# Moving the entry of a fourth attention: key products earlier, values in banks of their own, residual additions spread over four turns

## The chip, the cores and the metric

The kernel runs on one core of a Trainium2 chip. The metric is device time of one execution in microseconds; the median of several runs is compared. TensorE (PE) does the matrix products, VectorE (DVE), ScalarE (ACT) and GpSimd (POOL) the rest; SyncE (SP) issues transfers.

## The reference

Eight stages follow one another on x of 8 batches x 512 rows x 256 features: four times a gated attention to a context of 8 x 64 rows and a gated feed-forward part, each on the layer-normalised x:

```python
x = x + tanh(g_xattn[i]) * attention_i(layernorm(x), ctx)
x = x + tanh(g_ffn[i])   * ffn_i(layernorm(x))
```

The change sits where the third feed-forward part (`L2_ffn`) passes into the fourth attention (`L3_xattn`). The third feed-forward part is a recurrence over 64 steps of 64 rows, of which the kernel makes 8 batches; its result uses the rows themselves and the last carried state:

```python
c = f * c + i * g                          # per step; f, i sigmoid, g tanh of x@w + c@u + b
h = tanh(x @ wo.T + c_final @ uo.T + bo)   # the ffn's output, added to x with its gate
```

The fourth attention has 16 heads of 16 features, softmax over the 64 context rows of a batch, and an output product; its output is added to x. Behind it comes a routed mixture of 8 experts.

## The kernel before

All of x stays on chip (`x_all`). PSUM has eight banks. Each engine runs one program, written out by hand stage by stage, in the order of its lines, and engines wait for each other by counting semaphores.

`L2_ffn` loops over the batches. `own` collects x @ wo for all batches; the state `cT` and `gates` live at the start of the work area. After the loop PE forms the carried products c_final @ uo (L2297, banks 2 and 3), the same 512 rows for every batch.

What is left of `L2_ffn` per batch b is its tail: a sum of `own` and the carried products (`tail_sum` on DVE for batches 0 and 1, `tail_sum_on_pool` on POOL, L2349, for the others), a tanh on ACT (`tail_tanh`, L2329) and the gated addition to x on DVE (`tail_add`, L2355). The tail is done inside `L3_xattn`, which takes the stage over (`s.handed`).

`L3_xattn` begins with key products (L671, banks 0 and 1), whose copies on ACT (L990) DVE spreads into block-diagonal keys `kbd` (L1233). Then it works in turns n, one batch each, pipelined over three turns and more:

- DVE's `stats(b)` (L1178 to L1184) gives mean and variance of the rows, POOL's `xn_scales(b)` (L1507 to L1512) a power, and ACT's `apply_norm(b)` (L1069) the normalised rows. PE transposes them (`turn_xn`, L695), ACT copies them (`copy_xnT`, L995), PE forms queries (L701), ACT copies those (L1001).
- `scores(n, f)` (L726, two halves f, banks 0 to 3) are reduced by DVE's `maxima(n, f)` (L1270). DVE splits the maxima into bf16 parts (`split_max`, L622 to L628), PE transposes them (`turn_max`, L738), and `scores_of_keys` (L747, L750) forms the shifted scores of the batch before, in the same banks, so it waits for the maxima. ACT takes exponentials (L1007).
- `values`, `denominators`, reciprocals (L1280), a spread of them by SP's transfers, `normalise` (L1289), the output product (L783) and `add_out` (L1296) follow in later turns; from turn 3 on, the routing of the next stage too, which starts on DVE with `norm_stats` (L1364).
- POOL adds the output bias to x (`add_bias`, L1534) and, from turn 4, scatters rows.

The values of the context, two batches a product (`token_values(p)`, L687, 256 columns each), alternate between two banks in turn 0: pairs 0 and 1 behind the first scores, 2 and 3 behind the second. DVE adds their bias and places them (`place_values`, L1246).

At the entry, the order on PE is: carried products, key products, transposes and query of batch 0, turn 0. On DVE: sum, addition and statistics of batch 0, sum of batch 1, keys, addition and statistics of batch 1, additions of batches 2 and 3, and in turn 0 the additions of batches 4 to 7. POOL does the six other sums before its turns. Statistics of later batches are done in turns 0 to 2:

```python
s.stats_in_turn = {0: (2,), 1: (3, 4), 2: (5, 6, 7)} if L == "L3" else {n: (n + 2,) for n in range(B - 2)}
```

`x_updated` counts tiles of x that are done; ACT's first exponential of the stage, SP's loads for the next stage and PE's reuse of banks wait for it.

Of the kernel before, what the change touches and what calls it, by code (L numbers as in the profile page):

```python
# [478 lines left out]
def plan_xattn(s, T, sem, small):  # L479
# [43 lines left out]
    s.recip, s.recip_few = take(S), s.w.take(P)  # L523
# [11 lines left out]
    s.stats_in_turn = {0: (2,), 1: (3, 4), 2: (5, 6, 7)} if L == "L3" else {n: (n + 2,) for n in range(B - 2)}  # L535
# [128 lines left out]

def xattn_pe(pe, e, s):
    PS, nc = e.PS, e.nc
    pe.wait_ge(s.keys_loaded, 16 * len(s.first_loads))

    for f in range(KD):
        for k in range(KD):  # L670
            last = nc.tensor.matmul(PS[:, s.k_bank + f, :], s.wk[:, k, f * P:(f + 1) * P], e.ctx2T[:, k, :, 0:SC],  # L671
                                    start=k == 0, stop=k == KD - 1)
        last.then_inc(s.sems["k_psum"], 1)
# [9 lines left out]
    def token_values(p):  # L683
        wait_for(pe, s.sems["v_ready"], 2 * (p - 1))
        for i in range(2):
            for k in range(KD):
                last = nc.tensor.matmul(PS[:, BANK_O + p % 2, i * D:(i + 1) * D], e.ctx2T[:, k, 2 * p + i, :], s.wv[:, k, :],  # L687
                                        start=k == 0, stop=k == KD - 1)
        last.then_inc(s.sems["v_psum"], 1)
# [144 lines left out]
    for n in range(B if s.front else s.turns):  # L834
# [3 lines left out]
        if n == 0:  # L838
            token_values(0)
            token_values(1)  # L840
# [141 lines left out]
def xattn_act(act, order, e, s):  # L982
    PS, nc = e.PS, e.nc
    handed = s.handed if s.front else None
    if handed:
        tail_tanh(act, e, handed, 0)
    act.wait_ge(s.keys_loaded, 16 * len(s.first_loads))
    for f in range(KD):
        act.wait_ge(s.sems["k_psum"], f + 1)
        nc.scalar.activation(s.kT[:, f, :], PS[:, s.k_bank + f, :], ACT.Identity, bias=s.bk[:, f:f + 1]).then_inc(s.sems["k_ready"], 1)  # L990

# [109 lines left out]
    if m:  # L1101
        apply_norm(1)
    if handed:
        for b in range(4, 7):
            tail_tanh(act, e, handed, b)
    act.wait_ge(s.sems["keys"], 1)
    for n in range(B if s.front else s.turns):
# [6 lines left out]
        if handed and n == 0:  # L1114
            tail_tanh(act, e, handed, 7)
# [51 lines left out]
def xattn_dve(dve, order, e, s):  # L1167
# [26 lines left out]
    if handed:  # L1194
        tail_sum(dve, e, handed, 0)
        tail_add(dve, e, handed, 0)
    stats(0)
    if handed:
        tail_sum(dve, e, handed, 1)
# [186 lines left out]
    if handed:  # L1386
        tail_add(dve, e, handed, 1)
# [9 lines left out]
    if handed:  # L1397
        for b in range(2, 4):
            tail_add(dve, e, handed, b)
    for n in range(B if s.front else s.turns):  # L1400
# [6 lines left out]
        if n == 0:  # L1407
# [31 lines left out]
        if n == 0:  # L1439
# [60 lines left out]
def xattn_pool(pool, order, e, s):  # L1500
# [135 lines left out]
    for n in range(B if s.front else s.turns):  # L1636
        now, before, old, route, place = turn_of(s, n)
        if place:
            row_ends(n - 4)
        for b in s.stats_in_turn.get(n, ()):  # L1640
# [3 lines left out]
        if route:  # L1644
            norm_powers(n - 3)
# [558 lines left out]
def plan_ffn2(s, T, sem, small):  # L2204
# [17 lines left out]
    s.gates = take(3, KD, S)  # L2222
    s.a.at = s.a.end - (NT + TB) * D
# [1619 lines left out]
```

## Time and profile before

| | us |
|---|---|
| three runs | 2401.49, 2406.64, 2408.13 |
| median | 2406.64 |
| profiled execution, its own time | 2403.9 |
| span of its profile | 2401.9 |
| the entry: end of the last gate product to the start of turn 1 on PE | 1616.6 to 1667.0 |

The profile is of one execution. Times of rows count from the span's start. A view by time gives one line for instructions of one kind that follow one another; in brackets stands how long the engine was idle before it and who ended that.

### The profile page before, as it was taken

To read this page: it belongs to the slowest core of one execution; us is meant where nothing else is said; L and a number is where in the kernel's file an instruction comes from. 1 tells how busy PE (TensorE), PEld (TensorE's weight loads), DVE (VectorE), ACT (ScalarE), POOL (GpSimd) and SP (SyncE) were. 2 spreads that over 40 slices of the span, in tenths; PEclk is the share of its full clock that TensorE was granted. 3 is DMA by queue.
4 is the path that set the end of the run, shared out by engine and by line. 5 is a ranking of instruction groups with operands and counts; after the bars stand their busy time and mean duration, and the time that the engine had idled before them with its cause. 6 is when DMAs were issued, how large, how long until landed. Compare 5 with 4: busy or idle time off the path is not lost.

```text
span 2401.9 us, 42355 instructions
## 1 busy us (share of the span) xinstructions
PE 2271.8 (95%) x16202; PEld 1655.3 (69%) x16202; DVE 1338.5 (56%) x3005; ACT 969.2 (40%) x2308; POOL 636.5 (26%) x555
## 2 busy tenths in 40 slices
PE   6987999999999998898899999997999999999998
PEld 4554677776666665554567765544567999999997
DVE  6775654774555555766555543337777444444442
ACT  2476555553444443343233321224665322222222
POOL 3454222252001001221322300005355432222222
PEclk9999999999999999999999999998999999999999
DMA  6124101121001100120001009800135732222221
GB/s 219 58 92 145 36 19 67 41 91 51 27 27 51 30 27 19 45 94 23 18 1 37 1 13 329 286 0 3 53 110 203 269 69 36 37 36 34 34 36 27
DMA packets 85271, 167.85 MB, mean 70 GB/s; under 512 B 12976, under 2 KB 65968, under 8 KB 82488
## 3 DMA queue, kind: packets, MB, share of 16 engines
q1 hardware_dynamic: 47928, 115.95, 14.2%
q0 software_dynamic: 16368, 26.23, 5.6%
q10 hardware_dynamic: 20784, 23.06, 3.2%
q8 instruction: 128, 2.10, 0.4%
q14 instruction: 63, 0.52, 0.1%
HBM read 120.43 MB, written 77.45 MB: 82 GB/s over the span
## 4 chain that ended last, share of the span: by engine, by line
PE 83%; DVE 7%; issue 3%; DMA 3%; POOL 2%; ACT 2%; SPq 0%; DVEq 0%; POOLq 0%; ACTq 0%
PE PS L2590 12%; PE PS L2637 7%; PE PS L3200 5%; PE PS L3212 5%; PE PS L1711 5%; PE PS L1729 4%; PE PS L3269 4%; PE PS L3234 3%; PE PS L2237 3%; PE PS L701 3%; PE PS L2265 3%; PE PS L3260 3%; PE PS L783 3%; PE PS L3295 3%; DVE mem L1270 3%
## 5 line engine op out<-in xcount | busy, mean ns | idle before, releaser
L2590 PEld LDWEIGHTS PS<-ctx2T,x_all 128*128 128x128 f32 x2904 | 334.5, 192 | 4.6 <-DVE x_all L2905 1.3
L2590 PE MATMUL PS<-ctx2T,x_all 128*128 128x128 f32 x2904 | 335.1, 275 | 0.5 <-DVE x_all L2905 0.3
L2932 POOL DMA_INDIRECT out_x<-xnT,moe_small x71 | 134.9, 1900 | 382.7 <-ACT xnT L2745 326.3
L2637 PE MATMUL PS<-mem,moe_small 128*128 (+1 forms) x852 | 195.9, 380 | 1.1 <-ACT xnT L2745 0.8
L2637 PEld LDWEIGHTS PS<-mem,moe_small 128*128 128x128 f32 x852 | 156.3, 190 | 20.3 <-issue 2.0
L2905 DVE COPY x_all<-mem 128x2816 f32 x66 | 107.6, 1631 | 89.7 <-issue 87.2
L1270 DVE TENSOR_REDUCE mem<-PS 128x32 f32<-128x2048 f32 x48 | 109.9, 2290 | 83.2 <-PE PS L726 83.1
L3730 POOL TENSOR_TENSOR mem<-mem,moe_small 128x512 f32<-128x512 f32 x64 | 82.2, 1304 | 206.3 <-DVE moe_small L3595 206.3
L3585 DVE TENSOR_REDUCE moe_small<-PS 128x2 f32<-128x1024 f32 x64 | 78.4, 1226 | 101.4 <-PE PS L3260 101.4
L3410 ACT ACTIVATE mem<-PS,moe_small 128x128 f32<-128x128 f32 x256 | 90.1, 378 | 93.2 <-DVE moe_small L3580 93.2
L3269 PEld LDWEIGHTS PS<-consts,mem 128*128 128x128 f32 x768 | 87.6, 141 | 53.1 <-issue 51.6
L1729 PE MATMUL PS<-mem 128*128 128x256 f32 x512 | 118.7, 386 | 5.6 <-DVE x_all L1861 4.7
L3419 ACT ACTIVATE mem<-PS,moe_small 128x512 f32<-128x512 f32 x128 | 86.9, 684 | 88.1 <-DVE moe_small L3585 85.9
L3160 POOL DMA_INDIRECT mem<-routed_out,moe_small x32 | 30.9, 967 | 336.5 <-DMA routed_out<-mem 329.1
L1711 PE MATMUL PS<-mem 128*128 128x512 f32 x256 | 114.2, 594 | 1.2 <-ACT mem L1778 1.2
L1729 PEld LDWEIGHTS PS<-mem 128*128 128x128 f32 x512 | 96.9, 193 | 24.3 <-issue 5.7
L783 PE MATMUL PS<-mem 128*128 128x256 f32 x384 | 99.3, 407 | 9.0 <-DVE mem L1289 8.9
L2830 DVE TENSOR_TENSOR moe_small<-PS,moe_small 128x128 f32<-128x128 f32 x71 | 20.7, 291 | 153.7 <-ACT moe_small L2736 153.6
L3269 PE MATMUL PS<-consts,mem 128*128 128x128 f32 x768 | 101.0, 275 | 0.5 <-DVE mem L3603 0.5
L701 PE MATMUL PS<-xnT,mem 128*128 128x512 f32 x192 | 91.4, 620 | 6.3 <-ACT xnT L995 6.3
L3200 PE MATMUL PS<-xnT,mem 128*128 128x512 f32 x192 | 95.2, 618 | 1.1 <-ACT xnT L3385 1.1
L783 PEld LDWEIGHTS PS<-mem 128*128 128x128 f32 x384 | 74.2, 202 | 31.5 <-issue 17.4
(418 smaller groups left out, 4599.7 us busy)
## 6 DMA issues: line engine op xcount, KB each, us to landing
slots<-in_trash_rows SPq DMA_DIRECT2D x8, 4290.0 KB, 63.6
mem<-in_L_ffn_experts SPq DMA_DIRECT2D x9, 2176.0 KB, 14.1
mem<-recips SPq DMA_DIRECT2D x41, 256.0 KB
xn<-slots ACTq DMA_DIRECT2D x53, 130.0 KB, 2.1
x_all<-in_x SPq DMA_DIRECT2D x8, 512.0 KB, 8.0
unit_rows<-moe_small ACTq DMA_DIRECT2D x8, 512.0 KB, 2.9
xn<-unit_rows SPq DMA_DIRECT2D x8, 512.0 KB, 4.5
mem<-unit_rows SPq DMA_DIRECT2D x8, 512.0 KB, 3.9
```

The costliest lines, as they stand in the source:

```text
L701: last = nc.tensor.matmul(PS[:, BANK_M + f, :], s.wq[:, k, f * P:(f + 1) * P], e.xnT[:, k, :], start=k == 0, stop=k == KD - 1)
L783: last = nc.tensor.matmul(PS[:, y_bank(s, b, t // 2), (t % 2) * D:(t % 2 + 1) * D], s.o[:, b % 2, f, t * P:(t + 1) * P], s.wo[:, f, :], st ...
L1270: dve.tensor_reduce(s.max[:, :, 8 * f:8 * f + 8], PS[:, 0:G, :].rearrange("p g (a k) -> p g a k", k=SC), AX_X, ALU.max).then_inc(s.sems["m ...
L1711: last = e.nc.tensor.matmul(e.PS[:, 2 + n % 2, :], s.w1[:, k, n * P:(n + 1) * P], s.hT[:, k, :], start=k == 0, stop=k == KD - 1)
L1729: last = nc.tensor.matmul(PS[:, 6 + t % 2, 0:D], s.yT[:, n, t * P:(t + 1) * P], s.w2[:, n, :], start=n == 0, stop=n == KF - 1)
L2590: last = e.nc.tensor.matmul(e.PS[:, moe_bank(j, part), c * P:(c + 1) * P], w[:, k, :], m.rowT[:, j % 2, k, :], start=k == 0, stop=k == KD - 1)
L2637: last = e.nc.tensor.matmul(e.PS[:, MOE_BANK_Y, 0:D], m.hT[:, j % 2, n, :], w[:, :, at:at + D], start=n == 0, stop=n == KE - 1)
L2905: dve.tensor_copy(m.w[:, (j + EARLY) % 2, :, :].rearrange("p k n -> p (k n)"), s.experts[:, bass.ds(expert, 1), 0:KD * WIDE].rearrange("p ...
L2932: e.nc.gpsimd.indirect_dma_start(s.T["out"], bass.IndirectOffsetOnAxis(s.token[:, j % 4:j % 4 + 1], 0), m.result[:, j % 4, :], None, compu ...
L3200: last = nc.tensor.matmul(PS[:, BANK[p.heavy, "k", j], :], s.wk[p.heavy][:, k, m * P:(m + 1) * P], columns(p, j)[:, k, :], start=k == 0, s ...
L3212: last = nc.tensor.matmul(PS[:, BANK[p.heavy, "v", j], t * P:(t + 1) * P], columns(p, j)[:, k, t * P:(t + 1) * P], s.wv[p.heavy][:, k, m * ...
L3269: last = nc.tensor.transpose(PS[:, BANK_PT + h, n * P:(n + 1) * P], s.probs[:, par, h, n * P:(n + 1) * P], e.ident)
```

## The change

Key products move ahead of the carried products, into a function that `L2_ffn`'s PE program calls behind its loop. For that the keys' memory is moved behind `cT` and `gates`. All four value products follow the carried ones at once, each pair in a bank of its own (4 to 7), before the transposes of batch 0, which need banks 6 and 7 and so wait for DVE to place pairs 2 and 3. Batch 0's normalised rows are made by DVE (`apply(0)`) instead of ACT. POOL's sums of batches 4 to 7 go into turns 0 to 3, at the head of the turn. ACT's tanh of batches 3 to 7 goes into turns 0 to 4, behind the copies of the next rows. DVE's addition of batch 3 goes to the end of turn 0, those of batches 4 to 7 to turns 1 to 4, right behind the first maxima. Statistics go one batch a turn, turns 0 to 5. The additions count on a semaphore of their own (`added`), and `x_updated` is posted once after the fourth.

```diff
-    s.kbd = take(B, KD, P)
-    s.qT = take(3, KD, S)
+    if L == "L3":
+        s.qT, s.recip = take(3, KD, S), take(S)
+    else:
+        s.kbd, s.qT = take(B, KD, P), take(3, KD, S)
...
+    if L == "L3":
+        s.a.at = max(s.a.at, s.previous.gates_end)
+        s.kbd = take(B, KD, P)
...
-    s.stats_in_turn = {0: (2,), 1: (3, 4), 2: (5, 6, 7)} if L == "L3" else {n: (n + 2,) for n in range(B - 2)}
+    s.stats_in_turn = {n: (n + 2,) for n in range(B - 2)}
+    s.value_pairs = (2, 3, 0, 1) if L == "L3" else tuple(range(B // 2))
+    s.value_bank = [4 + p if L == "L3" else BANK_O + p % 2 for p in range(B // 2)]
...
+def xattn_keys_pe(pe, e, s):
+    if s.front:
+        pe.wait_ge(e.sems_cleared, s.k - 1)
+        pe.sem_inc(e.spare, 1)
+    pe.wait_ge(s.keys_loaded, 16 * len(s.first_loads))
+    for f in range(KD):
+        for k in range(KD):
+            last = e.nc.tensor.matmul(e.PS[:, s.k_bank + f, :], s.wk[:, k, f * P:(f + 1) * P], e.ctx2T[:, k, :, 0:SC],
+                                      start=k == 0, stop=k == KD - 1)
+        last.then_inc(s.sems["k_psum"], 1)
...
 def xattn_pe
+    if s.front:
+        pe.wait_ge(s.weights_loaded, 16 * len(s.loads))
+        pe.wait_ge(s.handed.sems["gate_ready"], 3 * KD * B)
+        for p in s.value_pairs:
+            token_values(p)
+        pe.wait_ge(s.sems["v_ready"], 4)
     for k in range(KD):
         turn_xn(0, k)
...
-        if n == 0:
+        if n == 0 and not s.front:
             token_values(0)
             token_values(1)
...
 def xattn_act
-    if handed:
-        tail_tanh(act, e, handed, 0)
     act.wait_ge(s.keys_loaded, 16 * len(s.first_loads))
...
+    if handed:
+        tail_tanh(act, e, handed, 0)
...
-    if m:
-        apply_norm(0)
-    if handed:
-        tail_tanh(act, e, handed, 1)
     for k in range(KD):
         copy_xnT(0, k)
     if handed:
-        for b in range(SUMS_ON_DVE, 4):
-            tail_tanh(act, e, handed, b)
+        tail_tanh(act, e, handed, 1)
...
+    if handed:
+        tail_tanh(act, e, handed, 2)
     if m:
         apply_norm(1)
-    if handed:
-        for b in range(4, 7):
-            tail_tanh(act, e, handed, b)
...
         if n + 1 < B:
             for k in range(KD):
                 copy_xnT(n + 1, k)
-        if handed and n == 0:
-            tail_tanh(act, e, handed, 7)
+        if handed and n + 3 < B:
+            tail_tanh(act, e, handed, n + 3)
...
 def xattn_dve
     if handed:
+        tail_sum(dve, e, handed, 0)
+        tail_add(dve, e, handed, 0)
+        stats(0)
+        dve.wait_ge(s.weights_loaded, 16 * len(s.loads))
+        place_values(2)
+        place_values(3)
+        apply(0)
+        tail_sum(dve, e, handed, 1)
+        place_values(0)
+        place_values(1)
         tail_add(dve, e, handed, 1)
     stats(1)
...
     if handed:
-        for b in range(2, 4):
-            tail_add(dve, e, handed, b)
+        tail_add(dve, e, handed, 2)
...
         if now:
             maxima(n, 0)
...
-        if handed and n == 0:
-            for b in range(4, 6):
-                tail_add(dve, e, handed, b)
+        if handed and 1 <= n < B - 3:
+            tail_add(dve, e, handed, n + 3)
         if route:
             norm_stats(n - 3)
...
         if handed and n == 0:
-            for b in range(6, B):
-                tail_add(dve, e, handed, b)
+            tail_add(dve, e, handed, 3)
+            dve.wait_ge(handed.sems["added"], 4)
+            dve.sem_inc(e.x_updated, NT)
...
 def xattn_pool
     if handed:
         xn_scales(0)
-        for b in range(2, 5):
+        for b in range(2, 4):
             tail_sum_on_pool(pool, e, handed, b)
     xn_scales(1)
-    if handed:
-        for b in range(5, B):
-            tail_sum_on_pool(pool, e, handed, b)
...
+        if n + 4 < B:
+            tail_sum_on_pool(pool, e, handed, n + 4)
+        if route:
+            norm_powers(n - 3)
         for b in s.stats_in_turn.get(n, ()):
             xn_scales(b)
         if n + 1 < B:
             add_bias(n + 1)
-        if route:
-            norm_powers(n - 3)
...
 def ffn2_pe
+    pe.wait_ge(s.xnT_ready, KD * (B + 1))
+    xattn_keys_pe(pe, e, s.next)
     pe.wait_ge(s.sems["c_ready"], B + 1)
...
 def tail_add
-    dve.scalar_tensor_tensor(tiles, f.own[:, b * TB:(b + 1) * TB, :], f.gate, tiles, ALU.mult, ALU.add).then_inc(e.x_updated, TB)
+    dve.scalar_tensor_tensor(tiles, f.own[:, b * TB:(b + 1) * TB, :], f.gate, tiles, ALU.mult, ALU.add).then_inc(f.sems["added"], 1)
```

## Rows read from the trace of the kernel before

**Rows 1.** PE by time, the entry: start, us, engine, line, operation

```profile
1620.30 6.76 PE L2297 MATMUL PS<-mem 128*128 128x256 f32 x16 [3.71 <-DVE mem L2379]
1626.90 3.60 PE L671 MATMUL PS<-ctx2T,mem 128*128 128x512 f32 x8
1636.52 2.80 PE L695 MATMUL PS<-consts,xn 128*128 128x128 f32 x8 [6.02 <-ACT xn L1069]
...
1646.36 1.17 PE L726 MATMUL PS<-mem 32*128 32x128 f32 x32 [0.87 <-ACT mem L1001]
1647.46 3.72 PE L687 MATMUL PS<-mem,ctx2T 128*128 128x256 f32 x16
...
1666.46 0.59 PE L738 MATMUL PS<-consts,mem 128*128 128x128 bf16 x4 [4.71 <-DVE mem L1246]
```

**Rows 2.** Table by stretches: stretch, length, busy us by engine, PEclk, DMA share, GB/s

```profile
1620.30:1626.90 6.60, 6.60 (x16) 5.30 (x17) 0.00 (x0) 0.00 (x0) 0.00 (x0) 0.53 0.00 0
```

**Rows 3.** ACT by time, the entry

```profile
1635.87 2.07 ACT L1069 ACTIVATE xn<-x_all,moe_small,mem 128x256 f32<-128x256 f32 x4 [4.65 <-POOL moe_small L1512]
...
1653.53 1.06 ACT L2329 ACTIVATE mem<-mem 128x1024 f32<-128x1024 f32 x1 [0.29 <-POOL mem L2349]
```

**Rows 4.** DVE by time, end of the recurrence and entry

```profile
1609.59 1.38 DVE L298 TENSOR_SCALAR xn<-x_all,mean_var,rstd 128x256 f32 x4 [1.22 <-POOL rstd L338]
...
1627.21 1.23 DVE L2338 TENSOR_TENSOR mem<-PS,mem 128x1024 f32<-128x1024 f32 x1 [6.96 <-PE PS L2297]
...
1632.86 0.17 DVE L1184 TENSOR_SCALAR mem<-mem 128x4 f32<-128x4 f32 x1
...
1639.00 2.56 DVE L2355 SCALAR_TENSOR_TENSOR x_all<-mem,tg,x_all 128x1024 f32<-128x1024 f32 x1 [0.73 <-ACT mem L2329]
...
1651.22 0.88 DVE L1246 TENSOR_TENSOR mem<-PS,mem 64x256 f32<-64x256 f32 x2 [0.56 <-PE PS L687]
1652.13 5.74 DVE L2355 SCALAR_TENSOR_TENSOR x_all<-mem,tg,x_all 128x1024 f32<-128x1024 f32 x2
...
1659.64 0.17 DVE L1184 TENSOR_SCALAR mem<-mem 128x4 f32<-128x4 f32 x1
...
1662.23 1.64 DVE L622 CAST mem<-mem 128x64 bf16<-128x64 f32 x1
```

**Rows 5.** POOL by time, the entry

```profile
1638.13 5.65 POOL L2349 TENSOR_TENSOR mem<-mem 128x1024 f32<-128x1024 f32 x2
...
1653.62 3.17 POOL L1534 TENSOR_TENSOR x_all<-x_all,mem 128x1024 f32<-128x1024 f32 x1
...
1661.48 2.34 POOL L1534 TENSOR_TENSOR x_all<-x_all,mem 128x1024 f32<-128x1024 f32 x1
```

**Rows 6.** DVE and PE by time, end of turn 2

```profile
1697.73 2.46 DVE L1289 TENSOR_TENSOR mem<-mem 128x512 f32<-128x512 f32 x1
...
1700.81 0.23 DVE L628 TENSOR_TENSOR mem<-mem 128x64 bf16<-128x64 f32 x1
...
1702.07 0.39 PE L738 MATMUL PS<-consts,mem 128*128 128x128 bf16 x4
```

**Rows 7.** DVE, ACT and PE by time, turn 3

```profile
1707.62 1.40 DVE L1364 BATCH_NORM_STATS2 moe_small<-x_all 128x6 f32<-128x256 f32 x4
1707.84 1.09 ACT L995 ACTIVATE xnT<-PS 128x512 f32<-128x512 f32 x2 [0.83 <-PE PS L695]
...
1714.33 2.29 DVE L1270 TENSOR_REDUCE mem<-PS 128x32 f32<-128x2048 f32 x1 [2.28 <-PE PS L726]
...
1717.08 1.14 PE L747 MATMUL PS<-mem 32*128 32x512 f32 x8
```

**Rows 8.** DVE by time, second maxima of turn 4

```profile
1735.05 2.29 DVE L1270 TENSOR_REDUCE mem<-PS 128x32 f32<-128x2048 f32 x1 [1.95 <-PE PS L726]
```

**Rows 9.** Groups of ACT by line, whole span: count, busy us, mean ns, idle before

```profile
L434 ACT ACT_TABLE_LOAD x1 | 1.3, 1283 | 2.7 <-issue 2.7
...
L1007 ACT ACT_TABLE_LOAD x1 | 1.3, 1283 | 1.4 <-PE PS L750 1.4
```

More of the change, by code:

```diff
@@ L516, in plan_xattn @@
     take = s.a.take
-    s.kbd = take(B, KD, P)
-    s.qT = take(3, KD, S)
+    if L == "L3":
+        s.qT, s.recip = take(3, KD, S), take(S)
+    else:
+        s.kbd, s.qT = take(B, KD, P), take(3, KD, S)
     s.gbo = take(D)
     s.mean_var, s.var_eps, s.rstd = take(NT, 2), take(NT), take(NT)
+    if L == "L3":
+        s.a.at = max(s.a.at, s.previous.gates_end)
+        s.kbd = take(B, KD, P)
     s.probsT = take(KD, 4, S)
     s.o = take(2, KD, S)
-    s.recip, s.recip_few = take(S), s.w.take(P)
+    if L != "L3":
+        s.recip = take(S)
+    s.recip_few = s.w.take(P)
     s.recip_end = s.a.at
@@ L670, in xattn_pe @@
         for k in range(KD):
-            last = nc.tensor.matmul(PS[:, s.k_bank + f, :], s.wk[:, k, f * P:(f + 1) * P], e.ctx2T[:, k, :, 0:SC],
-                                    start=k == 0, stop=k == KD - 1)
+            last = e.nc.tensor.matmul(e.PS[:, s.k_bank + f, :], s.wk[:, k, f * P:(f + 1) * P], e.ctx2T[:, k, :, 0:SC],
+                                      start=k == 0, stop=k == KD - 1)
         last.then_inc(s.sems["k_psum"], 1)
+def xattn_pe(pe, e, s):
+    PS, nc = e.PS, e.nc
+    if not s.front:
+        xattn_keys_pe(pe, e, s)
     if s.handed and not s.front:
@@ L683, in token_values @@
     def token_values(p):
-        wait_for(pe, s.sems["v_ready"], 2 * (p - 1))
+        if not s.front:
+            wait_for(pe, s.sems["v_ready"], 2 * (p - 1))
         for i in range(2):
             for k in range(KD):
-                last = nc.tensor.matmul(PS[:, BANK_O + p % 2, i * D:(i + 1) * D], e.ctx2T[:, k, 2 * p + i, :], s.wv[:, k, :],
+                last = nc.tensor.matmul(PS[:, s.value_bank[p], i * D:(i + 1) * D], e.ctx2T[:, k, 2 * p + i, :], s.wv[:, k, :],
                                         start=k == 0, stop=k == KD - 1)
@@ L866, in xattn_pe @@
             scores(n, 1)
-        if n == 0:
+        if n == 0 and not s.front:
             token_values(2)
@@ L1175, in stats @@
         if handed:
-            dve.wait_ge(e.x_updated, s.x_before - NT + TB * (b + 1))
+            dve.wait_ge(handed.sems["added"], b + 1)
         for t in range(TB):
@@ L1192, in apply @@
                               ALU.subtract, ALU.mult).then_inc(s.ln_ready, 1)
-    if handed:
[L1195 to L1199, printed above, removed]
+    if not handed:
+        stats(0)
     dve.wait_ge(s.keys_loaded, 16 * len(s.first_loads))
@@ L1238, in place_values @@
     def place_values(p):
-        dve.wait_ge(s.sems["v_psum"], p + 1)
+        dve.wait_ge(s.sems["v_psum"], s.value_pairs.index(p) + 1)
         dve.wait_ge(s.sems["zeroed"], 2)
-        src = PS[:, BANK_O + p % 2, :].rearrange("p (b j e d) -> p b j e d", b=2, e=2, d=HD)
+        src = PS[:, s.value_bank[p], :].rearrange("p (b j e d) -> p b j e d", b=2, e=2, d=HD)
         dst = s.vbd[:, 2 * p:2 * p + 2, :].rearrange("p b (j e d) -> p b j e d", e=2, d=HD)
@@ L1386, in xattn_dve @@
     if handed:
+        tail_sum(dve, e, handed, 0)
+        tail_add(dve, e, handed, 0)
+        stats(0)
+        dve.wait_ge(s.weights_loaded, 16 * len(s.loads))
[5 more added lines that the diff above has]
+        place_values(1)
         tail_add(dve, e, handed, 1)
@@ L1406, in xattn_dve @@
             maxima(n, 0)
-        if n == 0:
+        if n == 0 and not m:
             place_values(0)
             place_values(1)
-        if handed and n == 0:
-            for b in range(4, 6):
-                tail_add(dve, e, handed, b)
+        if handed and 1 <= n < B - 3:
+            tail_add(dve, e, handed, n + 3)
         if route:
@@ L1438, in xattn_dve @@
             ffn1_weights(dve, order, e, early, n - 6)
-        if n == 0:
+        if n == 0 and not m:
             place_values(2)
@@ L2222, in plan_ffn2 @@
     s.gates = take(3, KD, S)
+    s.gates_end = s.a.at
     s.a.at = s.a.end - (NT + TB) * D
```

5 lines of the change are left out of this document (1 added, 4 removed).

## Prediction

> **What bounds the kernel now.** I read the page first: one core, TensorE (PE) busy in nearly every slice, so time is to be had only where PE stands or runs slowly. Next came PE's timeline from the last turn of the recurrent stage to turn 1 of the fourth attention [rows 1]. The reader is to see three stops: 3.71 us ahead of the carried products (L2297), 6.02 ahead of the first transposes (L695), 4.71 ahead of the transposed maxima of turn 0 (L738). Then ACT, DVE and POOL over the same stretch [rows 3 to 5], to see for what PE waits: a serial path from L2338 over L1184 (DVE), the power (POOL) and the normalised rows (ACT, done at 1637.94) to PE. Last, turns 2 to 4 [rows 6 to 8], where PE hardly stands and DVE has some 2 us to spare ahead of its second maxima (L1270). That spare time is all the cover for what is moved there.
>
> One thing in rows 4 and 5 decides most of the sum. A DVE instruction that works from SBUF to SBUF waits for the end of a running POOL instruction: the cast at 1662.23 takes 1.64 because POOL's addition runs from 1661.48 to 1663.82. And the two engines take turns, instruction by instruction: the two residual additions at 1652.13 take 5.74 together, with POOL's 3.17 (a wait and 2.35 of work) between them; the one at 1639.00 takes 2.56 and gets in between two POOL sums, which then take 5.65 instead of 4.7. Alone an addition is 1.28 ((5.74 - 3.17) / 2).
>
> **The change part by part.** *Key products.* Eight matmuls, 3.60 us [rows 1], move into the 3.71 us stop. The carried products start at 1620.3 as now, but with no stop ahead of them, so I price them at 3.72, the row at 1647.46 behind dense work: 3.0 gained. The other end is 6.76, the row as it stands: nothing gained. On DVE the block-diagonal keys (four products) and six short set-ups now come ahead of the first sum. They have from 1620.3 to 1624.2; at the 1.38 that four tensor-scalars take [rows 4], doubled for their width, they fit by a few tenths, and I charge nothing (at most 0.5). L2338 so starts at 1624.2, and T, the end of L1184, is 5.82 later as now (1627.21 to 1633.03): T = 1630.0.
>
> *Rows of batch 0 from ACT to DVE.* Now ACT ends them at T + 4.9. After the change DVE does them behind two pairs of placed values (four instructions of 0.44 [rows 4]), from T + 1.6; alone they would end at T + 3.0. But POOL's first sum starts at T + 1.67 (the same step of batch 2 goes from 1659.81 to 1661.48 [rows 4, 5]) and a second sits right behind it, 2.34 each. By turns they push the last tile to T + 1.6 + 1.38 + 4.68 = T + 7.7 = 1637.7. Bounds: T + 3.0 if DVE keeps its run together, T + 7.7 if not. I take the latter, as both pairs of rows show the handover. So the first normalised rows are ready at 1637.7 against 1637.94 now, and the scores of turn 0 start at 1646.2 against 1646.36. The 3 us are given back.
>
> *Turn 0.* DVE's sum, placed values, addition and statistics of batch 1 end at about 1644.3 (from 1637.7: 1.2 + 1.8, the wait for the second tanh, 1.28, and 1.94, which is 1657.87 to 1659.81 in rows 4). POOL needs 1.7 more; ACT is free when the scores start, since they wait for its last copy, so at 1646.1; it does one tanh (1.06) that now stands ahead, and 2.07 of rows [rows 3], to 1649.2. Transposes and copies of 1.4 (an estimate: a few tenths of transposes behind the last tile and two copies in a row), a query of 3.7 (the shape of L671), scores of 1.17 and maxima of 2.29 follow to 1657.8. PE no longer has 3.72 of token values in front of the transposes and 3.72 behind the scores, and DVE no longer has the 5.74 and the placed values in between. Then the split of the maxima: POOL's bias addition runs to 1658.0 and the sum of batch 5 is queued behind it, so the cast is let through, the rest waits 2.34: split done at 1661.3, L738 there instead of 1666.46. Gain 5.1; bounds 4 (all waits fall badly) and 7.7 (the split meets no POOL).
>
> *Turn 1.* One addition and one batch of statistics (3.2) stand where two batches of statistics (3.9) stood: 0.
>
> *Turn 2.* One batch of statistics instead of three, but the addition of batch 5 waits for its tanh, which ACT issues behind its copies of the next rows; the second maxima start when they do now. POOL has the sum of batch 7 behind its bias addition: when the normalisation gets through at 1700.19, POOL goes next, to 1702.5, and the split takes 0.85 more [rows 6], to 1703.4, while L738 is due at 1702.07. Loss 1.4; bounds 0 and 1.4.
>
> *Turns 3 and 4.* The addition stands at the head of DVE's turn, and what it waits for comes late: ACT's copies end at 1708.93, the tanh behind them at 1709.9, the addition at 1711.2. DVE's routing statistics (L1364), everything else of the turn queued behind, start 3.6 later than 1707.62 [rows 7]. Add 1.94 for the statistics of batch 5, take off the 2.28 of idle time: the second maxima are 3.3 late. They now end at 1716.62, and L747 starts at 1717.08, so 0.4 is spare: loss 2.9. Turn 4 repeats the pattern with ACT's copies 0.7 earlier in the turn and 1.95 of idle time [rows 8]: loss 2.6. Bounds: 0 (if ACT's tanh came early, which its order excludes) and 3.3 each. Turn 5 gets 1.94 of statistics only, against an idle time like that of rows 8: 0.
>
> *At nothing.* The tanh ahead of the exponentials fits in ACT's waits but for some tenths that PE doesn't feel. The one post of x_updated after the fourth addition comes earlier than the eighth addition now; SP's small loads and ACT's first exponential are behind it. POOL's scatters start later behind the statistics' powers; nothing asks for them for two turns. The new addresses move no work.
>
> Sum: -5.1 + 0 + 1.4 + 2.9 + 2.6 = +1.8 us. The profiled execution took 2403.9, so 2405.7; the median of the runs shown lies 2.7 above it, so the forecast for a median is 2408.4: no change, for about 0.3%, 7.2 us, is what a measurement of this kernel tells from none.
>
> **The rivals.** *A: DVE keeps its run together.* Its first tile starts at T + 1.6, just ahead of POOL; if POOL then waits for all four, rows are ready at 1633.0, and of the 4.7 some 3 to 5 reach L738 (POOL's sums then stand against the next additions); the split of turn 2 loses nothing either. 1.8 - 1.4 - 4 = -3.6, a median of 2403. Against it stand the 5.74 and 3.17 [rows 4, 5]. The Trainium skill (SBUF — State Buffer, Who interferes with whom) says that issue order decides who blocks, for the whole instruction. By that rule the first tile goes first, which is this rival; the trace agrees for one instruction (the cast at 1662.23, 1.64) and shows the handover behind it.
>
> *B: as drawn.* No port wait in the entry and no wait for a tanh in turns 3 and 4: 5.1 + 4.7 + 2.6 = 12.4 gained, a median of 2394. For it: the trace shows none of these steps in their new places. Against: ACT's order in turn 3 [rows 7].
>
> *C: the key products come late.* Nothing in the trace shows how long PE needs from the end of the loop to its next instruction, as it stood there anyway. If that is all of 3.71, the key products run in front of the carried ones behind a stop, at the low clock: the last carried product lands 3.6 later than now instead of 3.0 earlier. The path to L738 is serial, so +1.8 + 6.6 = +8.4, a median of 2415. The rows speak neither for nor against it. It decides from 5.4 us of lateness.
>
> *D: table loads.* If Tanh and Exp did not share a table, turns 2 to 4 would each load twice, and each turn's chain over tanh and addition would be 1.28 later [rows 9]: +3.8, a median of 2412. Against: L434 loads for a Tanh, and the exponentials of the first attention ran without a load, since L1007 has one load only, in this stage [rows 9]. The Trainium skill (ScalarE: Activation LUTs, What ACT_TABLE_LOAD costs) prices a switch at 2.66 with a drain, by which D would be 8.0 on top; no row here shows the drain's part.
>
> **How the numbers follow.** Forecast 0.50, A 0.17, B 0.13, C 0.10, D 0.07, anything else 0.03. The forecast's own range, from its bounds and the scatter of medians, is 2404 to 2412. The range 2398 to 2415 leaves out B and about half of C, 0.18. Faster by over 0.3% is B and the edge of A: 0.15. Slower by over 0.3% is most of C, part of D and of the rest: 0.13. Within: 0.72.
>
> **What would show it.** In the changed profile the carried products should take about 3.7 us straight behind eight key products. The four tiles of batch 0 on DVE should spread over some 6 us with POOL's sums between them. L738 of turn 0 should come some 45 us after the last gate product's end (1616.6), now 50. In turns 3 and 4 DVE should stand for ACT's tanh at the head of the turn, and PE should stand for DVE's maxima 2 to 3 us ahead of its second shifted scores. No table load but one should stand in the stage. Tiles together within 2 us mean A; no PE stop in turns 3 and 4 means B; a stop ahead of the key products means C. I am wrong beyond the range if the port does not hand over as read, or if turns behind the fourth change, where I expect none.

## The result, and the profile of the changed kernel

The changed kernel takes 2422.29 us (median of 6 runs, 2420.28 to 2423.76); the kernel before, run on the same chip, 2405.97 (2401.49 to 2408.75). The ratio is 1.0064, 95% interval 1.0052 to 1.0075: some 15 us slower by the ratio, 16.3 by the two medians. The forecast was 2408.4, with a range of 2398 to 2415; it missed.

The two profiled executions have spans of 2420.3 and 2401.9 us. Of the difference of 18.4 us, 2.97 lie ahead of the change: the last gate product ends at 1619.56 instead of 1616.59, in stages that were not touched (over the eleven kernels measured here it ends between 1615.4 and 1621.3). The rest, 15.4, is lost behind it. From here on times are taken from that end, and turns from the first scores of one batch to the first scores of the next on PE.

The entry first. The changed kernel by time, all engines, lines of the entry (columns as in [rows 1]):

```profile
1623.27 3.72 PE L2321 MATMUL PS<-mem 128*128 128x256 f32 x16 [0.28 <-DVE mem L2403]
...
1632.63 0.17 DVE L1201 TENSOR_SCALAR mem<-mem 128x4 f32<-128x4 f32 x1
...
1634.48 4.69 POOL L2373 TENSOR_TENSOR mem<-mem 128x1024 f32<-128x1024 f32 x2
1634.55 5.41 DVE L1208 TENSOR_SCALAR xn<-x_all,mem 128x256 f32<-128x256 f32 x4
1637.12 0.45 PE L712 MATMUL PS<-consts,xn 128*128 128x128 f32 x1 [3.22 <-DVE xn L1208]
1639.37 1.97 PE L712 MATMUL PS<-consts,xn 128*128 128x128 f32 x7 [1.81 <-DVE xn L1208]
...
1648.90 1.17 PE L743 MATMUL PS<-mem 32*128 32x128 f32 x32 [0.87 <-ACT mem L1024]
...
1663.28 0.39 PE L755 MATMUL PS<-consts,mem 128*128 128x128 bf16 x4 [3.51 <-issue]
```

The carried products (L2321) take 3.72, not the 6.76 of [rows 1]; the four tiles of batch 0 (L1208) take 5.41, as POOL's two sums stand between them; the transposed maxima of turn 0 (L755) come 43.7 us after the last gate product, before 49.9. Up to there the change gains.

The end of turn 0 in the changed kernel, PE, POOL and DVE by time:

```profile
1653.27 5.40 PE L718 MATMUL PS<-xnT,mem 128*128 128x512 f32 x8 [0.79 <-ACT xnT L1018]
...
1659.85 2.34 POOL L2373 TENSOR_TENSOR mem<-mem 128x1024 f32<-128x1024 f32 x1
...
1662.24 0.20 DVE L631 CAST mem<-mem 128x64 bf16<-128x64 f32 x1
```

The query of batch 1 (L718) takes 5.40 at a granted clock of 0.68, and the split of the maxima (from L631) starts just behind POOL's sum (L2373) and does not wait for it.

Then the turns. Tables by stretches (columns as in [rows 2]: PE busy is the third number, the granted clock stands ahead of the last two). Turns 2 to 4 of the kernel before:

```profile
1683.59:1704.17 20.58, 18.86 (x204) 11.19 (x205) 16.52 (x39) 11.39 (x17) 6.71 (x10) 0.92 0.11 34
1704.17:1724.61 20.44, 20.33 (x233) 13.66 (x233) 14.64 (x46) 13.44 (x22) 4.04 (x2) 1.00 0.15 47
1724.61:1745.27 20.66, 20.43 (x234) 13.73 (x233) 15.65 (x53) 15.11 (x28) 12.79 (x15) 1.00 0.31 103
```

and turns 2 to 5 of the changed one:

```profile
1680.14:1705.72 25.58, 21.61 (x204) 13.16 (x205) 14.51 (x23) 12.94 (x19) 6.07 (x5) 0.80 0.12 39
1705.72:1733.68 27.96, 25.34 (x233) 17.18 (x232) 17.88 (x56) 14.20 (x23) 5.43 (x5) 0.82 0.07 25
1733.68:1761.49 27.81, 25.26 (x234) 17.06 (x233) 20.25 (x63) 15.99 (x28) 14.60 (x18) 0.82 0.24 77
1761.49:1782.13 20.64, 20.42 (x234) 13.72 (x233) 18.94 (x62) 15.09 (x28) 11.35 (x15) 1.00 0.24 81
```

The reader is to see two things in each of turns 2 to 4. PE stands longer (turn minus busy; a stop is a time in which PE executes nothing): 3.97 instead of 1.72, 2.62 instead of 0.11, 2.55 instead of 0.23, together 7.1 more. And the same number of matmuls (204, 233, 234) is busy longer: 2.75, 5.01 and 4.83 more, together 12.6, at a granted clock of 0.80 to 0.82 instead of 0.92 to 1.00. This extra busy time is called slow work below. Nearly two thirds of the loss in these turns is not waiting but slow work.

How the two hang together, by time in the changed kernel, turns 2 and 3 (DVE, ACT, POOL and PE):

```profile
1686.40 1.06 ACT L2353 ACTIVATE mem<-mem 128x1024 f32<-128x1024 f32 x1
...
1687.49 1.28 DVE L2379 SCALAR_TENSOR_TENSOR x_all<-mem,tg,x_all 128x1024 f32<-128x1024 f32 x1 [3.44 <-ACT mem L2353]
1688.70 0.95 DVE L1293 RECIPROCAL mem<-PS 128x128 f32<-128x128 f32 x1
...
1696.09 2.35 POOL L2373 TENSOR_TENSOR mem<-mem 128x1024 f32<-128x1024 f32 x1
1696.19 2.79 DVE L1302 TENSOR_TENSOR mem<-mem 128x512 f32<-128x512 f32 x1 [1.87 <-DMA mem<-recips]
...
1699.04 3.78 PE L800 MATMUL PS<-mem 128*128 128x256 f32 x8 [3.22 <-DVE mem L1302]
...
1711.45 1.28 DVE L2379 SCALAR_TENSOR_TENSOR x_all<-mem,tg,x_all 128x1024 f32<-128x1024 f32 x1 [2.19 <-ACT mem L2353]
...
1719.34 1.06 PE L816 MATMUL PS<-consts,mem 128*128 128x128 f32 x8 [1.67 <-ACT mem L1074]
...
1721.36 1.78 PE L764 MATMUL PS<-mem 32*128 32x512 f32 x8 [0.95 <-DVE mem L1283]
...
1723.50 3.58 PE L827 MATMUL PS<-moe_small,x_all 128*128 128x8 f32 x16
...
1726.93 3.76 PE L800 MATMUL PS<-mem 128*128 128x256 f32 x8
```

DVE's addition (L2379) waits for ACT's tanh (L2353). In turn 3 that ends in two stops of PE, 1.67 ahead of the transposes of the rows to route (L816) and 0.95 ahead of the second shifted scores (L764), which wait for DVE's maxima. L816 still takes 1.06; behind the second stop every form runs slowly: the output product (L800) takes 3.76 at a granted clock of 0.50. Two rows of the kernel before, DVE in turn 2 and PE in turn 3, stand against these:

```profile
1688.34 0.96 DVE L1280 RECIPROCAL mem<-PS 128x128 f32<-128x128 f32 x1 [1.12 <-PE PS L776]
...
1720.33 1.97 PE L783 MATMUL PS<-mem 128*128 128x256 f32 x8
```

The reciprocal of turn 2 starts 4.8 us into the turn, in the changed kernel (L1293) 8.6; the output product of the same form takes 1.97. Turn 4 shows the same as turn 3 with stops of 1.52 and 0.95.

### The profile page after: what moved, and what is told of

Read it like the earlier page. It is cut to its first block and busy times, and to the rows that moved or that the text cites. A ratio compares the mean times of both kernels' runs of the same rounds, so it can differ in the third digit from the quotient of the medians.

```text
span 2420.3 us, 42350 instructions
## 1 busy us (share of the span) xinstructions
PE 2285.5 (94%) x16202; PEld 1664.5 (69%) x16202; DVE 1347.0 (56%) x3009; ACT 966.7 (40%) x2304; POOL 631.5 (26%) x555
## 5 line engine op out<-in xcount | busy, mean ns | idle before, releaser
L1750 PE MATMUL PS<-mem 128*128 128x256 f32 x512 | 118.8, 386 | 5.6 <-DVE x_all L1882 4.7
L800 PE MATMUL PS<-mem 128*128 128x256 f32 x384 | 104.6, 423 | 11.9 <-DVE mem L1302 11.9
L800 PEld LDWEIGHTS PS<-mem 128*128 128x128 f32 x384 | 77.8, 212 | 34.3 <-issue 16.0
L718 PE MATMUL PS<-xnT,mem 128*128 128x512 f32 x192 | 93.7, 633 | 5.9 <-ACT xnT L1018 5.9
```

The lines of the kernel that those rows point to most:

```text
L718: last = nc.tensor.matmul(PS[:, BANK_M + f, :], s.wq[:, k, f * P:(f + 1) * P], e.xnT[:, k, :], start=k == 0, stop=k == KD - 1)
L800: last = nc.tensor.matmul(PS[:, y_bank(s, b, t // 2), (t % 2) * D:(t % 2 + 1) * D], s.o[:, b % 2, f, t * P:(t + 1) * P], s.wo[:, f, :], st ...
L1750: last = nc.tensor.matmul(PS[:, 6 + t % 2, 0:D], s.yT[:, n, t * P:(t + 1) * P], s.w2[:, n, :], start=n == 0, stop=n == KF - 1)
```

## The experiments

All times are medians in us; the ratio is to the kernel before on the same chip, with its 95% interval.

| kernel | time | before | ratio |
|---|---|---|---|
| the change | 2422.29 | 2405.97 | 1.0064 (1.0052 to 1.0075) |
| add_behind_split | 2401.05 | 2407.96 | 0.9973 (0.9963 to 0.9983) |
| tanh_first | 2406.44 | 2407.96 | 0.9993 (0.9981 to 1.0005) |
| fillers | 2413.29 | 2407.96 | 1.0028 (1.0015 to 1.0042) |
| fillers_short | 2415.31 | 2408.71 | 1.0025 (1.0007 to 1.0043) |
| entry_only | 2405.21 | 2407.96 | 0.9989 (0.9979 to 0.9999) |
| spread_only | 2418.42 | 2408.71 | 1.0054 (1.0037 to 1.0071) |
| late_sums | 2396.21 | 2408.71 | 0.9940 (0.9919 to 0.9961) |
| late_sums_scatter | 2394.79 | 2408.71 | 0.9940 (0.9923 to 0.9958) |
| stop_in_before | 2426.05 | 2405.88 | 1.0083 (1.0069 to 1.0097) |

The entry (end of the last gate product to the first scores) and the turns, worked out from the starts on PE in one profiled execution of each kernel:

| kernel | entry | 0 | 1 | 2 | 3 | 4 | 5 | 6 |
|---|---|---|---|---|---|---|---|---|
| before | 29.77 | 20.62 | 16.61 | 20.58 | 20.44 | 20.66 | 20.66 | 20.65 |
| the change | 29.34 | 14.70 | 16.54 | 25.58 | 27.96 | 27.81 | 20.64 | 21.37 |
| add_behind_split | 29.25 | 14.70 | 16.61 | 19.42 | 20.44 | 20.71 | 20.84 | 21.38 |
| tanh_first | 29.37 | 15.04 | 16.61 | 19.85 | 21.10 | 25.40 | 20.53 | 21.38 |
| fillers | 29.30 | 14.69 | 16.59 | 24.96 | 24.37 | 24.58 | 20.64 | 21.37 |
| fillers_short | 29.24 | 14.70 | 16.61 | 22.85 | 24.69 | 23.03 | 20.72 | 21.38 |
| entry_only | 31.97 | 17.72 | 18.21 | 19.25 | 20.44 | 20.65 | 20.66 | 20.65 |
| spread_only | 28.98 | 19.16 | 16.61 | 22.71 | 26.36 | 27.96 | 20.52 | 21.38 |
| late_sums | 22.57 | 17.64 | 16.15 | 19.44 | 20.43 | 20.72 | 20.83 | 21.39 |
| late_sums_scatter | 22.57 | 17.54 | 16.25 | 19.45 | 20.43 | 21.03 | 20.84 | 20.74 |
| stop_in_before | 28.96 | 19.75 | 18.74 | 20.58 | 29.57 | 30.79 | 20.54 | 20.64 |

**add_behind_split: the addition behind the split of the maxima.**

```diff
-        if handed and 1 <= n < B - 3:
-            tail_add(dve, e, handed, n + 3)
         if route:
             norm_stats(n - 3)
...
             split_max(dve, order, s, n)
+        if handed and 1 <= n < B - 3:
+            tail_add(dve, e, handed, n + 3)
```

> The changed kernel with one edit: DVE's additions of batches 4 to 7 stand behind the split of the maxima in turns 1 to 4, not behind the first maxima; nothing else moves. Theory (late tanh, then the clock): in the changed kernel turns 2, 3 and 4 lose 5.0, 7.5 and 7.2 us against before; 2.3 + 2.7 + 2.6 of it are PE stops that go back to the wait for ACT's tanh at the head of DVE's turn, and 2.8 + 4.8 + 4.6 are PE work at the lower clock behind these stops. With the addition behind the split the tanh is long done, so stops and slow stretches go: about 2422 - 19 = 2403 (2401 to 2407), turns 3 and 4 at 20.6 to 20.8 each, granted clock 1.00 in them. Rival (crowded DVE): the 1.28 of addition and the 1.94 of statistics are too much for the turn wherever they stand; then the second maxima stay late by over a microsecond and the time stays at 2412 to 2418. Rival (the new entry itself leaves the pipeline in a worse order): no change, 2422.

2401.05, some 21 us less than the change. Turns 2 to 4 by stretches:

```profile
1678.38:1697.80 19.42, 18.78 (x204) 11.23 (x204) 12.45 (x22) 12.10 (x18) 6.10 (x5) 0.91 0.11 39
1697.80:1718.24 20.44, 20.33 (x233) 13.66 (x232) 18.87 (x56) 14.16 (x23) 5.44 (x5) 1.00 0.12 35
1718.24:1738.95 20.71, 20.49 (x233) 13.64 (x232) 19.70 (x62) 16.07 (x29) 11.42 (x15) 1.00 0.24 77
```

Turns 3 and 4 lose nothing against the kernel before; turn 2, at a clock of 0.91, keeps the slow start that it has there too (0.92). The stops and slow stretches that the change made are gone together, though DVE does the same additions and statistics in the turn. DVE has room for them; only the place of the waiting instruction was wrong. The rivals of a crowded DVE and of a bad entry fall.

**tanh_first: ACT's tanh ahead of its copies.**

```diff
+        if handed and n + 3 < B:
+            tail_tanh(act, e, handed, n + 3)
         if n + 1 < B:
             for k in range(KD):
                 copy_xnT(n + 1, k)
-        if handed and n + 3 < B:
-            tail_tanh(act, e, handed, n + 3)
```

> The changed kernel with one edit: in turns 0 to 4 ACT's tanh stands ahead of its two copies of the next rows, not behind them; DVE's addition stays at the head of its turn. Theory (late tanh, then the clock): the addition no longer waits for tanh, but it and the statistics still stand ahead of the second maxima, 3.2 us against 2.3 of idle time and 0.4 to spare; the stops of turns 3 and 4 shrink from 2.6 to about 0.5 each, and with that the clock holds: 2404 to 2410. If the clock falls whatever the length of the stop: about 2422 - 6 = 2416. Rival (crowded DVE): the wait for tanh only hid that DVE has too much, 2414 to 2420. Rival (the entry): 2422.

2406.44, as expected in sum, but not turn by turn: turns 2 and 3 are mended (19.85, 21.10), turn 4 is not (25.40). PE by time, turns 3 and 4:

```profile
1712.27 1.14 PE L764 MATMUL PS<-mem 32*128 32x512 f32 x8 [0.74 <-DVE mem L1283]
1713.20 0.42 PE L767 MATMUL PS<-mem 32*128 32x512 bf16 x4
1713.56 1.95 PE L827 MATMUL PS<-moe_small,x_all 128*128 128x8 f32 x16
...
1732.31 1.07 PE L816 MATMUL PS<-consts,mem 128*128 128x128 f32 x8 [0.23 <-ACT mem L1074]
1734.33 1.14 PE L764 MATMUL PS<-mem 32*128 32x512 f32 x8 [0.96 <-DVE mem L1283]
1735.27 0.42 PE L767 MATMUL PS<-mem 32*128 32x512 bf16 x4
1735.62 2.38 PE L827 MATMUL PS<-moe_small,x_all 128*128 128x8 f32 x16
1737.85 3.76 PE L800 MATMUL PS<-mem 128*128 128x256 f32 x8
```

A stop of 0.74 in turn 3 cost itself and no more; stops of 0.23 and 0.96 in turn 4 were followed by the output product at 3.76. That stops of about half a microsecond keep the clock, as I had put it, is so in one turn and not in the next.

**fillers and fillers_short: PE at work through the stops.** In the second the counts are 1, 6 and 5 instead of 2, 12 and 9.

```diff
+        def filler(count):
+            for _ in range(count):
+                nc.tensor.matmul(PS[:, BANK_M, 0:D], s.wq[:, 0, 0:P], s.wq[:, 1, :], start=True, stop=True)
...
+                if n in (3, 4):
+                    filler(9)
                 turn_y(n - 3)
+        if m and n == 2:
+            filler(2)
         if before:
             scores_of_keys(n - 1, 1, min(2 * n + 2, 2 * B))
...
+        if m and n == 2:
+            filler(12)
         if old:
             project_out(n - 2, 0)
```

> The changed kernel with 32 matmuls more, whose results nobody reads: 2 and 12 in turn 2 ahead of the second shifted scores and the first output product, 9 each in turns 3 and 4 ahead of the transposes of the rows to route. One takes 0.25 us, so they fill PE's stops (3.7, 2.6 and 2.5 us) and no wait is shortened. Theory (late tanh, then the clock): with PE at work through the stops the granted clock stays at the upper level, and 2.8 + 4.8 + 4.6 = 12.2 us go, less a microsecond where a filler is longer than its stop: about 2411 (2409 to 2414). Rival (stops alone; the slow stretches come from something else): no gain, 2422 to 2424, as PE does 7.9 us of work more.

> The same as the kernel with fillers, but with 1 and 6 of them in turn 2 and 5 each in turns 3 and 4. There a filler took 0.46 us, not the 0.25 I had reckoned with (each is two passes), so they outlasted the stops by 1.5 us in turns 3 and 4 and by 2.9 in turn 2; 17 fillers are 7.8 us against stops of 8.9. Theory (late tanh, then the clock): the upper clock is held with all waits as in the changed kernel, so turns 2 to 4 take 22.7, 23.2 and 23.2 instead of 25.6, 28.0 and 27.8: 2422.3 - 12.2 = 2410 (2407 to 2412). Rival (it was the length of the fillers that held the clock, or the stops left over let it fall): 2415 to 2422.

2413.29 and 2415.31; by their ratios 9 us less than the change, with more work on PE. Turns 2 to 4 of the kernel with the longer fillers:

```profile
1679.89:1704.85 24.96, 24.96 (x232) 16.40 (x232) 13.92 (x23) 12.10 (x18) 6.09 (x5) 0.93 0.12 38
1704.85:1729.22 24.37, 24.26 (x251) 17.08 (x250) 18.02 (x56) 14.27 (x23) 5.43 (x5) 1.00 0.10 30
1729.22:1753.80 24.58, 24.36 (x252) 17.14 (x251) 18.75 (x63) 16.11 (x29) 12.08 (x16) 1.00 0.22 68
```

The first lies in its range of 2409 to 2414. PE hardly stands (0.1 and 0.2) and the clock is 1.00 in turns 3 and 4: with the stops filled and every wait of DVE left in, the slow work is gone. This run separates the clock from the wait. The shorter fillers bring turns 2 and 4 to 22.85 and 23.03, as expected, but turn 3 only to 24.69: a stop of 0.45 was left there, and behind it the output product took 3.49 (clock 0.56 in it, 0.93 in the turn). In the profiled execution the sum over turns 2 to 4 is 10.8 less than in the change. The median, 2415.31, missed its range of 2407 to 2412 and lies at the edge of the rival's, 2415 to 2422, by which stops that are left let the clock fall; turn 3 bears that rival out in part. Executions of this kernel lie between 2400.5 and 2421.6, those with the longer fillers between 2406.2 and 2422.5, against 3.5 us of scatter in the change; why they scatter so is not shown.

**entry_only and spread_only: each half alone.** The first puts POOL's sums, the tanh, the additions and the statistics back to where they stood before; its core:

```diff
-    s.stats_in_turn = {n: (n + 2,) for n in range(B - 2)}
+    s.stats_in_turn = {0: (2,), 1: (3, 4), 2: (5, 6, 7)} if L == "L3" else {n: (n + 2,) for n in range(B - 2)}
...
-        if handed and 1 <= n < B - 3:
-            tail_add(dve, e, handed, n + 3)
+        if handed and n == 0:
+            for b in range(4, 6):
+                tail_add(dve, e, handed, b)
```

> The changed kernel with the other half undone: the entry stays changed (key products ahead of the carried ones, values in own banks, rows of batch 0 on DVE), but the tail stands as before: POOL's six sums ahead of the turns, ACT's tanh of batches 1 to 7 before and in turn 0, DVE's additions of batches 2 and 3 ahead of turn 0 and of 4 to 7 in it, statistics of several batches in turns 1 and 2. Theory (late tanh, then the clock): turns 2 to 4 are those of before, 20.6 us in turns 3 and 4 at clock 1.00; of the entry's gain at the maxima of turn 0 (6.2 in the changed kernel) 1 to 5 is left, since the additions stand in turn 0 again: 2401 to 2406. Rival (the entry itself is what costs): 2415 or more.

2405.21, within 0.3% of before; turns 3 and 4 are 20.44 and 20.65. The entry costs nothing by itself. It gains next to nothing by itself either: the transposed maxima of turn 0 come 0.5 earlier than before, where 1 to 5 were expected, so the 6.2 of the change needs both halves (the spread tail alone gives 2.2).

The second undoes the entry and keeps the spread; its core:

```diff
-    pe.wait_ge(s.xnT_ready, KD * (B + 1))
-    xattn_keys_pe(pe, e, s.next)
...
-        if n == 0 and not s.front:
+        if n == 0:
             token_values(0)
             token_values(1)
```

> The other half alone: the tail is spread as in the changed kernel (POOL's sums, ACT's tanh, DVE's additions and statistics over turns 0 to 5), but the entry is that of before (key products behind the carried ones, values in turn 0 in two banks, rows of batch 0 on ACT, DVE's first sum ahead of the keys). Theory (late tanh, then the clock): turns 2 to 4 lose what they lose in the changed kernel, 5.0 + 7.5 + 7.2 us; turn 0 gets shorter by 0 to 5, as four additions leave it: 2420 to 2427. Rival (the entry costs, the spread does not): 2402 to 2408.

2418.42, 1.0054 against the change's 1.0064: the spread tail alone gives nearly the whole loss, a little less than the 2420 to 2427 expected. Turns 2 and 3 by stretches:

```profile
1680.18:1702.89 22.71, 18.75 (x204) 11.56 (x204) 13.47 (x22) 12.04 (x18) 6.07 (x5) 0.92 0.13 39
1702.89:1729.25 26.36, 23.74 (x234) 16.24 (x233) 19.10 (x56) 15.10 (x24) 5.43 (x5) 0.87 0.10 31
```

Its stops in turns 2 to 4 are 3.96, 2.62 and 2.55, to 0.01 those of the change. Yet turns 2 and 3 lose less (2.1 and 5.9 instead of 5.0 and 7.5): the same stop is not always followed by as much slow work.

**stop_in_before: a stop in the kernel before.**

```diff
+        if handed and n in (3, 4):
+            for _ in range(4):
+                order.mark(dve.tensor_tensor(handed.last, handed.last, handed.last, ALU.max))
+                order.settle()
         if route:
             norm_stats(n - 3)
```

> The kernel before, with none of the change, and four instructions more on DVE at the head of turns 3 and 4, ahead of the routing statistics (a maximum of the carried products with themselves, 1.2 to 1.3 us each, which changes nothing). DVE has 2.3 and 2.0 us to spare ahead of its second maxima there and PE some 0.4, so PE should stop for about 2.6 us in each of the two turns, as it does in the changed kernel. Theory (a stop of this length costs itself and the upper clock behind it): turns 3 and 4 take 27.5 to 28.5 us instead of 20.4 and 20.7, 14 to 15 us in all, about 2420. Rival (the slow stretches of the changed kernel have another cause, a stop costs only itself): turns of 23 to 23.5, about 5 us in all, 2411.

2426.05. Turns 3 and 4 by stretches, with nothing of the change in the kernel:

```profile
1707.73:1737.30 29.57, 26.57 (x234) 17.83 (x233) 19.63 (x50) 14.14 (x22) 4.05 (x2) 0.77 0.10 32
1737.30:1768.09 30.79, 26.57 (x234) 17.84 (x233) 21.17 (x57) 15.48 (x27) 12.99 (x15) 0.78 0.23 74
```

PE stands 3.0 and 4.2 us in them, more than the 2.6 I had aimed at, and is busy 6.2 and 6.1 longer; the turns lose 9.1 and 10.1, together 19.3 where 14 to 15 were expected. Waits of DVE, with no tanh and no new entry, are enough for stops and slow work together; the rival by which a stop costs only itself falls.

**late_sums: POOL's sums out of the way of batch 0's rows**, on top of add_behind_split.

```diff
         xn_scales(0)
-        for b in range(2, 4):
-            tail_sum_on_pool(pool, e, handed, b)
+        pool.wait_ge(s.ln_ready, TB)
+        tail_sum_on_pool(pool, e, handed, 2)
     xn_scales(1)
+    if handed:
+        tail_sum_on_pool(pool, e, handed, 3)
```

> The kernel with the additions behind the split (2401.05), and POOL's first sum waits until DVE has made the four tiles of batch 0, its second stands behind the power of batch 1. In the entry the four tiles took 5.41 us, as POOL's two sums stood between them; alone four such instructions take about 1.4. Theory (SBUF port by turns): the four tiles end 4 us earlier, the scores of turn 0 start 3 to 5 us earlier, and the transposed maxima of turn 0 3 to 4, less what the later sums hold up behind (the addition of batch 2 stands ahead of the first maxima): 2397 to 2399. Rival (DVE has its own order, the port costs nothing): the tiles still take over 4 us, 2401.

2396.21. DVE by time:

```profile
1636.27 1.38 DVE L1208 TENSOR_SCALAR xn<-x_all,mem 128x256 f32<-128x256 f32 x4
```

The same four instructions, 5.41 in the change, take 1.38. The first scores come 6.7 us earlier than in add_behind_split (22.57 against 29.25), more than the 4 of the tiles, as the query behind them then runs at full speed (3.67 at a clock of 1.00 instead of 5.82 at 0.63). Of it 2.9 goes back in turn 0: the rows of batch 1 do not come as much earlier, PE waits 2.17 for them instead of 0.26, and the transposes and the query behind that wait take 1.1 longer.

**late_sums_scatter: the first scatters ahead of the late statistics.**

```diff
+        if place:
+            if now:
+                pool.wait_ge(s.sems["scores"], 2 * n + 2)
+            scatter(n - 4, 0, 3)
         for b in s.stats_in_turn.get(n, ()):
             xn_scales(b)
         if n + 1 < B:
             add_bias(n + 1)
         if place:
-            if now:
-                pool.wait_ge(s.sems["scores"], 2 * n + 2)
-            scatter(n - 4, 0, 3)
```

> The kernel with late sums, and from turn 4 on POOL's first three scatters stand ahead of the powers of the statistics and the bias addition, as they come before them in time in the kernel before. With the additions behind the split turn 6 takes 21.38 us against 20.65, as POOL's scatters of turn 5 run on into turn 6 and its routing power comes late, and about 1 us more goes in turn 7. Theory (late scatters): turns 6 and 7 as before, 1 to 2 us less than the kernel with late sums. Rival (the power of batches 6 and 7 comes so late that ACT's normalised rows are late for the next transposes): 1 to 5 us more.

2394.79, the lowest median, 0.6% under the kernel before; against late_sums the ratio is the same, 0.9940, so a gain of 1 to 2 us is not shown. Turn 6 is back at 20.74, as expected; turn 4 gives 0.3 of it back, and turn 7 takes 20.86 against 20.55 in late_sums.

## Why the prediction was wrong, point by point

*The entry* went as forecast up to the first scores. The last variance of batch 0 ends 13.2 us after the last gate product (forecast 13.4), and the first scores start at 29.3 (29.6). The transposed maxima of turn 0 come 6.2 earlier than before (5.1), and that is partly luck, as two steps missed and nearly cancelled. The query of batch 1 took 5.40 and not 3.7, so the second maxima end 42.6 after the last gate product and not 41.2; and the split behind them met no POOL instruction, where 2.34 of waiting had been reckoned with. Rival A is out, as the tiles do spread, and late_sums shows that POOL's sums are what spreads them. The Trainium skill (SBUF — State Buffer, Who interferes with whom) has the shared port held by one engine for a whole instruction; 5.41 with the sums and 1.38 without agree, and the handover stands between the instructions: PE's transposes start at 1637.12 and 1639.37, one behind each of POOL's two sums. Rival C is out: the key products start 0.2 ahead of the modelled end of the last gate product. Rival D is out: one table load in the stage, at 1669.57. Rival B is out, as the tiles do spread and PE does stand in turns 3 and 4.

*Turn 1* is 16.54 against 16.61, as forecast.

*Turn 2* is the first failed step: "Loss 1.4; bounds 0 and 1.4". It lost 5.0. I followed the addition's wait to the second maxima and not to the reciprocal that stands behind it on DVE. That reciprocal now starts 8.6 us into the turn (before 4.8). Its result goes out through SP's transfers and is back 7.5 us after the reciprocal's start, 1.87 after DVE wants it, so the normalisation starts 1.9 later in the turn. POOL's sum, which I had placed at the split, then holds it to 2.79, only 0.3 more than POOL's bias addition did before (2.46). Together PE stood 2.25 longer, and 2.75 of slow work followed.

*Turns 3 and 4* are the second: "loss 2.9" and "loss 2.6". The chain was the one named (the addition at the head of the turn, the tanh behind ACT's copies, PE standing until the second maxima are done, part of it already ahead of the rows to route), and the stops have about the size forecast: 2.5 and 2.3 more than before. The term is mis-sized because a stop was priced at its length. With the slow work behind it the turns lost 7.5 and 7.2. The row that says so was in the prediction: behind the 3.71 stop of the entry the carried products took 6.76 instead of 3.72 at a clock of 0.53 [rows 1, 2]. I used it for the stop that the change fills and not for the stops that it makes. stop_in_before and the two filler kernels show this term by itself. The Trainium skill (TensorE: Matmul & The Clock Gate, HAM oscillation — how this bites in real kernels) describes a kernel in which every burst behind a wait starts at the lower clock and pays for it each time; turns 2 to 4 here agree in that each pays anew behind its stops, 12.6 us of slow work in all, but not every stop here is followed by it (0.74 in tanh_first, turn 3).

*At nothing* missed by a little: of POOL's scatters I wrote that nothing asks for them for two turns. In turn 5 they start behind the power of batch 7 and run into turn 6, where the routing power waits for POOL: 0.7 in turn 6, which late_sums_scatter gives back. Turn 7, where no change was expected either, loses 1.5: its stops are those of before (3.1), but the same 217 matmuls are busy 18.80 instead of 17.26.

The account: -6.4 up to the first scores of turn 1, -0.1, +5.0, +7.5, +7.2, 0.0 and +0.7 in turns 1 to 6, +1.5 in turn 7, together 15.4, and 2.97 of scatter ahead of the change.

What stays open is which stop brings the clock down, and for how long. Stops of 0.74 (tanh_first, turn 3) and of 0.64 (add_behind_split, turn 2) were followed by full speed, one of 0.45 (fillers_short, turn 3) by a slow product. Longer stops vary too. PE at the start of turn 2 in the kernel before and in entry_only, and behind the 3.71 stop of the entry in stop_in_before, whose entry is that of the kernel before:

```profile
1683.59 1.29 PE L726 MATMUL PS<-mem 32*128 32x128 f32 x32 [1.72 <-ACT mem L1007]
1684.81 1.93 PE L762 MATMUL PS<-mem 128*32 128x512 f32 x8
...
1686.57 1.17 PE L743 MATMUL PS<-mem 32*128 32x128 f32 x32 [1.72 <-ACT mem L1030]
1687.67 1.07 PE L779 MATMUL PS<-mem 128*32 128x512 f32 x8
...
1623.41 5.11 PE L2301 MATMUL PS<-mem 128*128 128x256 f32 x16 [3.71 <-DVE mem L2383]
```

Behind the same stop of 1.72 the same product takes 1.93 and 1.07, and behind the same 3.71 the carried products take 5.11 here and 6.76 in [rows 1]. So the slow work behind a stop can only be given as a range.

## What to carry to other kernels

Price a new stop of TensorE at its own length plus the slow work behind it; here 0.6 to 4.0 us of standing added to a turn cost 1.0 to 3.6 times themselves (2.13 / 2.24 in turn 2 of spread_only, 5.0 / 2.25 in that of the change, 9.1 / 2.9 in stop_in_before, 4.7 / 1.3 in turn 4 of tanh_first), and busy time at an equal count of matmuls is where it shows. Put an instruction that may wait behind those for which others wait, and follow everything queued behind it, a round trip through a transfer above all: moving one addition a turn past the split turned 0.64% of loss into 0.27% of gain. Keep POOL's long SBUF instructions out of the few microseconds in which DVE's SBUF work sets the path.

## What the runs showed of the hardware that was not expected

- Two short stops of PE, 0.23 and 0.96, were followed by an output product of 3.76 instead of 1.97 (tanh_first, turn 4).
- Work that nobody reads can pay: the longer fillers put about 6.6 + 4.15 + 4.15 us of matmuls into PE's stops, and the kernel became some 9 us faster than the change without them. One filler took 0.46 (4.15 for 9), twice what I had reckoned.
- The same stop need not cost the same: 1.72 us at the end of turn 1 was followed by slow work in the kernel before and by none in entry_only, and in turn 7 of the change stops of 3.1 us, as before, were followed by 1.5 us more of busy time.
- Executions of one kernel scatter unequally: the change between 2420.3 and 2423.8, fillers between 2406.2 and 2422.5, fillers_short between 2400.5 and 2421.6. The cause is open.
